# Attention layer: the last 15 key tiles, which have no score maxima to compute, get another split of columns between GpSimd and VectorE, lose the adjacency matmuls on TensorE, and the finished sums are turned before they are normalised

**Profiler page.** How to read it: one execution, slowest core, us unless ns; L and a number is a source line. 1 busy time by engine, 2 the same in 40 slices (tenths; PEclk the granted TensorE clock), 3 DMA queues, 4 the chain that set the end, 5 groups by cost and what they waited for, 6 DMA issues and landing times. The chain is left out here.

```text
span 400.0 us, 12261 instructions; the slowest of 8 cores (399.0 to 400.0 us)
## 1 busy us (share of the span) xinstructions
PE 390.3 (98%) x4614; PEld 206.3 (52%) x4614; DVE 376.4 (94%) x937; ACT 368.1 (92%) x636; POOL 328.7 (82%) x276
## 2 busy tenths in 40 slices
PE   7999989999999999999999999999999999999997
PEld 3665934554554544545455545454445454544454
DVE  8797999899999999999999999999999999999763
ACT  6868897799999999999999999999999999998871
POOL 4021465599999999999999999999999999999991
PEclk9899999999999999999999999999999999999999
DMA  5999437401010101010101010101010101010100
GB/s 149 274 350 332 138 85 154 99 20 37 17 42 12 39 14 36 16 40 12 41 12 40 12 42 13 40 13 40 13 40 13 41 12 44 18 42 13 29 2 10
DMA packets 25480, 23.94 MB, mean 60 GB/s; under 512 B 18735, under 2 KB 21977, under 8 KB 24910
## 3 DMA queue, kind: packets, MB, share of 16 engines
q1 hardware_dynamic: 25422, 23.16, 21.4%
HBM read 19.55 MB, written 3.51 MB: 58 GB/s over the span
## 5 line engine op out<-in xcount | busy, mean ns | idle before, releaser
L613 POOL TENSOR_TENSOR ring<-ring,adj_sb 124x698 f32<-124x698 f32 x176 | 296.2, 1688 | 14.1 <-ACT ring L809 5.9
L809 ACT ACTIVATE ring<-t_ps 124x842 f32<-124x842 f32 (+1 forms) x176 | 146.9, 835 | 0.1
L1382 PE MATMUL o_ps<-ring,v_sb 124*9 124x339 f32 (+4 forms) x1408 | 133.1, 450 | 1.1 <-DVE o_sb L1088 0.5
L1197 PE MATMUL s_ps<-k_ops,q_ops 63*64 63x422 f16 (+3 forms) x684 | 127.7, 438 | 0.6 <-DVE part_max L1060 0.5
L1051 DVE TENSOR_REDUCE part_max<-s_ps 128x1 f32<-128x510 f32 (+1 forms) x171 | 114.2, 668 | 1.1 <-PE s_ps L1197 0.9
L1351 PE MATMUL t_ps<-q_ops,k_ops 64*64 64x512 f16 (+1 forms) x880 | 114.6, 418 | 0.4
L1060 DVE CUSTOM_DVE_ANT_0 diff<-s_ps,diff 128x422 f32<-128x422 f32 (+1 forms) x171 | 101.3, 592 | 1.2 <-ACT diff L753 0.7
L753 ACT ACTIVATE diff<-s_ps 128x422 f32<-128x422 f32 (+1 forms) x171 | 90.5, 529 | 5.7 <-PE s_ps L1197 2.9
L1197 PEld LDWEIGHTS s_ps<-pair_ops,q_ops 63*64 63x64 f16 x342 | 31.7, 182 | 92.5 <-issue 83.5
L1197 PE MATMUL s_ps<-pair_ops,q_ops 63*64 63x422 f16 (+1 forms) x342 | 76.5, 444 | 0.5 <-ACT diff L753 0.4
L1351 PEld LDWEIGHTS t_ps<-q_ops,k_ops 64*64 64x64 f16 x880 | 53.7, 189 | 30.1 <-ACT ring L809 18.1
(11 more groups left out here) (208 smaller groups left out, 318.6 us busy)
## 6 DMA issues: line engine op xcount, KB each, us to landing
adj_sb<-in_adj_t SPq DMA_DIRECT2D x2, 2708.0 KB, 22.8
k_ops<-k_split SPq DMA_DIRECT2D x68, 42.3 KB, 2.0
q_ops<-q_split SPq DMA_DIRECT2D x32, 84.6 KB, 2.6
adj_sb<-in_adj_t SPq DMA_DIRECT2D x1, 2031.0 KB, 33.3
ring<-in_wqk SPq DMA_DIRECT2D x1, 1024.0 KB, 19.3
ring<-in_adj_mine SPq DMA_DIRECT2D x1, 1001.0 KB, 10.2
v_sb<-v_rows SPq DMA_DIRECT2D x17, 47.6 KB
o_cols<-o_sb SPq DMA_DIRECT2D x45, 11.9 KB
```

Of the source, the lines that this page charges most:

```text
L613: tt(probs[t][A, cols], probs[t][A, cols], adj[A, t, cols], ALU.mult).then_inc(pool_probs, 1)
L809: nc.scalar.activation(probs[i][A, first:EDGES[2]], pair_ps[A, first:EDGES[2]], ACT.Exp, scale=SCALE).then_inc(exp_done, 1)
L1197: ins = mm(out[side:side + SCORE_ROWS, :], keys[:, side:side + SCORE_ROWS], moving, start=True, stop=True)
L1382: ins = mm(o_ps[32 * c:32 * c + VROW, at:at + w], v_sb[b][0:ROWS, t * VROW:(t + 1) * VROW], probs[t][0:ROWS, c0:c0 + w], start=t == 0, sto ...
```

**Starting point.**

| what | value |
|---|---|
| time, median of 3 runs | 401.86 us (401.4 to 401.92) |
| profiled execution, its own time | 401.77 us |
| its span in the profile, slowest core | 400.0 us (all cores 399.0 to 400.0) |
| granted clock of TensorE | 0.996 to 1.0 |
| busy share of the span | TensorE 98%, VectorE 94%, ScalarE 92%, GpSimd 82% |
| 340 to 360 us, 20.00 us: busy | TensorE 19.92, VectorE 19.91, ScalarE 19.93, GpSimd 19.19 |
| 384 to 388 us, 4.00 us: busy | TensorE 4.00, VectorE 2.73, ScalarE 2.87, GpSimd 3.95 |
| first exponential of the 15 last tiles starts | 362.45 us |
| last `weighted_sum` starts | 391.86 us |
| sums of slice 15 copied from PSUM; first use of the rows fetched back | 373.78 us, 380.10 us |

**Computes.**

```python
h = jnp.maximum(_layernorm(x), 0.0)
x = x + _L0_gnn_ref(h, adj, L0_gnn_weight, L0_gnn_bias)   # a hyperbolic graph layer, small
h = jnp.maximum(_layernorm(x), 0.0)
# attention layer: x (1354, 128), adj (1354, 1354), D = 128, H = 8
q = (h @ Wq.T).reshape(d, n, H)        # d = 128 slices, n = 1354 nodes
k = (h @ Wk.T).reshape(d, n, H)
v = (h @ Wv.T).reshape(d, n, H)
a = jnp.einsum('dnh,dmh->dnm', q, k) * d ** -0.5
a = softmax(a + adj + adj, axis=2)
out = jnp.einsum('dnm,dmh->dnh', a, v).reshape(n, H * d)
return x + out @ Wo.T
```

**Modification.** It acts on the last 15 tiles. GpSimd multiplies columns 0 to 512 and VectorE the other 842, which lie in two adjoining PSUM banks, of `t_ps` and `s_ps` by turns (`quiet_rest`). The adjacency matmuls are gone there; so that the product can cover columns 698 to 842 too, VectorE adds the two f16 halves of 11 of the tiles (`whole_scores`) and ScalarE takes the exponential (`whole_exp`), once for each tile of adj. ScalarE's exponentials are cut 512 and 842 where they were 512, 330 and 512. The finished sums are transposed first, in two parts of four heads with the row of ones beside the first; the reciprocal and the normalisation then work on PSUM. The lag falls in iterations 0, 2 and 4, the multiplications by Wo stand one in each of iterations 5 to 12, and four of those of the second part stand ahead of the last `weighted_sum`.

```diff
...
 QUARTER = BANK // D
 ROW_BANKS = [(b, QUARTER * b, min(QUARTER, TILES - QUARTER * b)) for b in range(-(-TILES // QUARTER))]
 LAST_LAG = 2
+CATCH_UP = (0, 2, 4)
 QUIET = (HEADS - 1) * TILES - LEAD
 OUT_ROWS = [HALF, LAST_BLOCK - HALF]
 EARLY_ROWS = 64
-NORM_HEADS = 2
-NORMS = H // NORM_HEADS
 LAST_QUIET = HEADS * TILES - QUIET
-RECIP_AT = (0, 9)
-NORM_AT = (1, 10)
-TURN_AT = (3, 12)
-LOW_AT = ((5, 7), (13, LAST_QUIET))
-HIGH_AT = ((6, 8), (14, LAST_QUIET))
-WEIGH_AT = (10, 11, 12, 13, 14, 14, LAST_QUIET, LAST_QUIET)
+TURN_SLOT = 96
+TURN_AT = ((1, 2), (9, 12))
+TURNS = ((0, 1, 2, 3, H), (4, 5, 6, 7))
+NORM_AT = ((2, 3), (9, 12))
+LOW_AT = ((2, 3), (10, 13))
+HIGH_AT = ((3, 4), (11, 14))
+WEIGH_AT = (5, 6, 7, 8, 9, 10, 11, 12)
 TURN_HEADS = H // 2
 LATE_BLOCK = (D + (HEADS - 2) * N) // D
 
...
 
 def lag_at(g):
 
-    return max(LAST_LAG, LAG - max(0, g - QUIET + 1))
+    return LAG - sum(g - QUIET >= k for k in CATCH_UP)
 
 
 def sums_beside(h, i):
...
         o_edge = sb("o_edge", [VROW, EDGE])
         o_last = sb("o_last", [P, SLOTS * D])
         last_sum = sb("last_sum", [P, 4, SLOTS])
+        recip_turned = sb("recip_turned", [P, 2, HALF])
         last_normed = sb("last_normed", [P, H, 4 * SLOTS])
 
 
 
         o_rows = [sb(f"o_rows{i}", [P, VROW, D]) for i in range(2)]
-        recip_sum = sb("recip_sum", [P, 2, D])
         o_t = sb("o_t", [P, H, MINE])
         y_rows = mine_sup
 
         s_ps = ps("s_ps", [P, 4, BANK])
         t_ps = ps("t_ps", [P, 3, BANK])
         o_ps = ps("o_ps", [P, BANK])
-        turn_ps = s_ps[:, 0:2, :].rearrange("p b (h r) -> p (b h) r", r=D)
-        Y_PARTS = [(0, slice(0, HALF), s_ps[:, 2, 0:D]), (1, slice(0, EARLY_ROWS), t_ps[:, 1, 0:D]), (1, slice(EARLY_ROWS, HALF), s_ps[:, 3, 0:D])]
+        turn_ps = [[s_ps[:, b, 0:4 * TURN_SLOT].rearrange("p (h r) -> p h r", r=TURN_SLOT) for b in banks] for banks in ((0, 1), (1, 1))]
+        sum_ps = [s_ps[:, b, 4 * TURN_SLOT:5 * TURN_SLOT] for b in range(2)]
+        Y_PARTS = [(0, slice(0, HALF), s_ps[:, 0, 0:D]), (1, slice(0, EARLY_ROWS), s_ps[:, 2, 0:D]), (1, slice(EARLY_ROWS, HALF), s_ps[:, 3, 0:D])]
 
         pair_ps = t_ps[:, 0:2, :].rearrange("p b c -> p (b c)")
         third_ps = [t_ps[:, 2, :], s_ps[:, 3, :]]
+        rest_ps = [a[:, b:b + 2, :].rearrange("p b c -> p (b c)")[:, 0:N - BANK] for a, b in ((t_ps, 1), (s_ps, 2))]
         proj_bank = [t_ps[:, b, :] for b in range(3)] + [o_ps[:]] + [s_ps[:, b, :] for b in range(3)]
         dot_ps = o_ps[:, 0:TILES]
         adj_ps = s_ps[:, 3, :]
...
...
 
         def pool_queries(h, i):
 
-            return POOLW_LAST if (h, i) == (HEADS, TILES - 1) else ADDED_AT
+            return ADDED_AT if after_tile(h, i) else BANK
 
         def tile_before(h, i):
 
...
             before = tile_before(h, i)
             return after_tile(*before) if before else FIRST_MAXIMA[-1]
 
-        def quiet_before(h, i):
-
-            return max(0, (h - 1) * TILES + i - QUIET)
+        def quiet_rest(h, i):
+
+            return rest_ps[((h - 1) * TILES + i - QUIET) % 2]
+
+        def whole_at(k):
+
+            return (k + QUIET) % TILES if 0 <= k < TILES else None
 
 
         def placing(h, g):
...
 
                 act.wait_ge(o_pads_set, 2)
                 act.wait_ge(wo_loaded, 32)
-                act.wait_ge(o_turned, 2 * i + p + 1)
+                act.wait_ge(normed, 2 * i + p + 1)
                 n, at, heads = OUT_ROWS[i], LEADROWS + i * HALF, slice(TURN_HEADS * p, TURN_HEADS * (p + 1))
-                nc.scalar.activation(o_t[:, heads, at:at + n], turn_ps[:, heads, 0:n], ACT.Copy, scale=earlier_sb[:, 1:2]).then_inc(o_t_low, 1)
+                nc.scalar.activation(o_t[:, heads, at:at + n], turn_ps[i][p][:, :, 0:n], ACT.Copy, scale=earlier_sb[:, 1:2]).then_inc(o_t_low, 1)
 
             def copy_turned_at(k):
 
...
                                              ACT.Exp, scale=SCALE).then_inc(exp_done, 1)
 
 
+            def whole_exp(k):
+
+                t = whole_at(k)
+                if t is not None:
+                    act.wait_ge(whole_scored, k + 1)
+                    nc.scalar.activation(adj[A, t, ADDED_AT:EDGES[2]], adj_score[k % 2][A, :], ACT.Exp, scale=SCALE).then_inc(whole_ready, 1)
+
             for h in range(1, HEADS + 1):
                 for i in range(TILES):
                     if h >= 2:
...
                         for stored in qk_stored:
                             for w in range(3):
                                 act.wait_ge(stored[w], 16)
-                    first = 0
-                    if not after_tile(h, i):
-                        first = EDGES[1]
-                        act.wait_ge(first_ready, quiet_before(h, i) + 1)
-                        nc.scalar.activation(probs[i][A, 0:first], pair_ps[A, 0:first], ACT.Exp, scale=SCALE).then_inc(first_done, 1)
                     act.wait_ge(shifted_ready, parts_before(h) + 2 * i + 1)
-                    nc.scalar.activation(probs[i][A, first:EDGES[2]], pair_ps[A, first:EDGES[2]], ACT.Exp, scale=SCALE).then_inc(exp_done, 1)
                     if after_tile(h, i):
+                        nc.scalar.activation(probs[i][A, 0:EDGES[2]], pair_ps[A, 0:EDGES[2]], ACT.Exp, scale=SCALE).then_inc(exp_done, 1)
                         relu_diff(*after_tile(h, i))
-                    act.wait_ge(shifted_ready, parts_before(h) + 2 * i + 2)
-                    third = third_ps[(h * TILES + i) % 2][A, 0:EXP_COLS[2][1]]
-                    nc.scalar.activation(third, third, ACT.Exp, scale=SCALE).then_inc(exp_done, 1)
+                        act.wait_ge(shifted_ready, parts_before(h) + 2 * i + 2)
+                        rest = third_ps[(h * TILES + i) % 2][A, 0:EXP_COLS[2][1]]
+                    else:
+                        nc.scalar.activation(probs[i][A, 0:BANK], t_ps[A, 0, :], ACT.Exp, scale=SCALE).then_inc(exp_done, 1)
+                        act.wait_ge(shifted_ready, parts_before(h) + 2 * i + 2)
+                        rest = quiet_rest(h, i)[A]
+                        if (h, i) == (HEADS, TILES - 1):
+                            nc.scalar.activation(rest[:, 0:BANK], rest[:, 0:BANK], ACT.Exp, scale=SCALE).then_inc(side_ready, 1)
+                            rest = rest[:, BANK:]
+                    nc.scalar.activation(rest, rest, ACT.Exp, scale=SCALE).then_inc(exp_done, 1)
+                    whole_exp((h - 1) * TILES + i + 1 - QUIET)
                     copy_turned_at((h - 1) * TILES + i - QUIET)
 
-            copy_turned_at(LAST_QUIET)
             act.wait_ge(tile_summed, sums_before(HEADS + 1))
             act.wait_ge(edge_added, 1)
             nc.scalar.activation(o_last[:], o_ps[:, 0:SLOTS * D], ACT.Copy).then_inc(sums_copied, 1)
...
                     dve.wait_ge(neg_max_placed[b], placed_of(h - 2))
                 nc.vector.tensor_reduce(neg_max[b][:, 0:n], part_max[b][:, 0:n, :], AX_X, ALU.max, negate=True).then_inc(neg_max_ready, 1)
 
-            def side_product(h, t):
-
-                dve.wait_ge(exp_done, parts_before(h) + 2 * t + 1)
-                cols = slice(POOLW_LAST, ADDED_AT)
-                tt(probs[t][A, cols], probs[t][A, cols], adj[A, t, cols], ALU.mult).then_inc(side_probs, 1)
-
-            def third_product(h, t):
-
+            def rest_product(h, t):
+
+                if after_tile(h, t):
+                    dve.wait_ge(exp_done, parts_before(h) + 2 * (t + 1))
+                    c0, w = EXP_COLS[2]
+                    tt(probs[t][A, c0:c0 + w], third_ps[(h * TILES + t) % 2][A, 0:w], adj[A, t, c0:c0 + w], ALU.mult).then_inc(vec_probs, 1)
+                    return
+                k, rest = (h - 1) * TILES + t - QUIET, quiet_rest(h, t)[A]
+                dve.wait_ge(whole_ready, min(k + 1, TILES))
+                done = 0
+                if (h, t) == (HEADS, TILES - 1):
+                    done = BANK
+                    dve.wait_ge(side_ready, 1)
+                    tt(probs[t][A, BANK:2 * BANK], rest[:, 0:BANK], adj[A, t, BANK:2 * BANK], ALU.mult).then_inc(side_probs, 1)
                 dve.wait_ge(exp_done, parts_before(h) + 2 * (t + 1))
-                c0, w = EXP_COLS[2]
-                tt(probs[t][A, c0:c0 + w], third_ps[(h * TILES + t) % 2][A, 0:w], adj[A, t, c0:c0 + w], ALU.mult).then_inc(vec_probs, 1)
+                tt(probs[t][A, BANK + done:N], rest[:, done:], adj[A, t, BANK + done:N], ALU.mult).then_inc(vec_probs, 1)
+
+            def whole_scores(k):
+
+                t = whole_at(k)
+                if t is None:
+                    return
+                if k >= 2:
+                    dve.wait_ge(whole_ready, k - 1)
+                elif k == 0:
+                    dve.wait_ge(adj_split, TILES)
+                tt(adj_score[k % 2][A, :], adj_halves[A, t, 0:ADDED], adj_halves[A, t, ADDED:2 * ADDED], ALU.add).then_inc(whole_scored, 1)
 
             def copy_sums(h):
                 dve.wait_ge(tile_summed, sums_before(h + 1))
...
 
             def recip_sums(i):
 
```

(121 more changed lines are left out.)

**Estimate beforehand.** The prediction took TensorE, the fullest engine, as the bound, needing about 25 us in the last 15 tiles; 401.86 less 2.0 (sooner last weighted sum) and 0.3 (moved products with Wo) gave about 399.5 us, between 397.4 and 401.4.

**Outcome.** Run time stayed within half a per cent, up by 0.31%.

| | before | after |
|---|---|---|
| time, median of 7 runs | 401.69 us | 403.06 us |
| ratio, 95% interval | | 1.0031 (1.0021 to 1.0041) |
| span of the profiled execution | 400.0 us | 401.2 us |
| VectorE busy, 360 to 392 us (sum of eight stretches) | 25.4 us | 29.4 us |
| first exponential of the 15 last tiles starts | 362.45 | 363.13 (+0.68) |

The kernel became slower by 0.3%. One of the seven executions of the kernel after, 421.51 us with a granted clock of 0.85 to 0.89 on four of its cores, is left out of the ratio. Up to 361 us the two traces lie within 0.1 us of each other; the five steps add up to +1.28 us.

A forecast was written before the change was run, and what follows sets the result against it.

The forecast's parts named there:

- 11 additions of about 0.2 us: Last 15 tiles, on VectorE: 11 additions at about 0.2 us each, part of what VectorE pays.
- no engine other than TensorE exceeds roughly 23 us: Last 15 tiles: every other engine stays at roughly 23 us or less, while TensorE needs about 25.
- Two alternating areas allow one tile in 1.5 us, more in the first iterations: Last 15 tiles: scores, exponentials and product, about 3.0 us together, alternate over two areas; early iterations slower through VectorE's maxima and TensorE's lag.
- TensorE's scores without adjacency: Last 15 tiles: dropping adjacency, 288 of 1642 columns streamed in 0.68 us, saves TensorE 0.12 us per tile, 1.8 in all.
- GpSimd's product: Last 15 tiles: at 512 columns it should take about 1.28 us, which takes GpSimd out of the race.
- VectorE's product of 842 columns: Last 15 tiles: about 1.1 us per tile at 685 ns per 512 columns, 6 us more in all.
- the 2 us forecast for the whole stage: End of the last 15 tiles: the last weighted sum should start 2 us sooner, near 389.8.
- the forecast 1.6 to 1.7: Late in the stage of the last 15 tiles: 1.6 to 1.7 us expected per tile.
- The 0.3 us for products with Wo placed ahead of the last weighted sum: End of the kernel: moving four products with Wo out of the way of the last transpositions gives 0.3 us more.
- The strongest way to the other side: Last 15 tiles: VectorE's finishing work delays next scores and ScalarE; 0.2 us lost per tile gives 402.8 us; slower: 0.06.

**Why the prediction was wrong.**

The forecast was 399.5 us, between 397.4 and 401.4, faster with a chance of 0.84; measured were 403.06 us against 401.69, slower by 0.31% (0.21 to 0.41). The step that failed first is the term "11 additions of about 0.2 us" on VectorE.

The table gives two stretches of the last 15 tiles, from the start of one 512-column exponential to that of another. The cores of a kernel agree within 0.1 us, save one core without the additions that waited for a transfer.

| kernel | first to fifth | fifth to fifteenth |
|---|---|---|
| before | 7.67 us | 19.07 us |
| after | 9.10 us | 18.55 us |
| additions on VectorE, one operand in PSUM | 8.77 us | 17.55 us |
| additions on GpSimd, second part turned one iteration later | 8.50 us | 17.32 us |
| no additions, no short exponentials | 8.28 us | 17.23 us |

**The main cause is the addition of the two f16 halves on VectorE, most of all its wait for GpSimd.** The forecast priced the 11 additions at about 0.2 us each, 2.2 us. In the kernel after they took 0.24 to 1.33 us, 7.16 us in all, because both operands lie in SBUF: one that came up during a product of GpSimd ended 0.16 us behind it (377.96 and 378.12; 379.67 and 379.84). The 842-column product stands behind the addition in VectorE's queue, and it empties the area for the scores of the tile after next. The forecast's "no engine other than TensorE exceeds roughly 23 us" failed with it: from the first of these exponentials to the last weighted sum VectorE is busy 27.5 of 30.3 us. With the additions moved to GpSimd and nothing left out, the ratio to the kernel before fell from 1.0031 to 0.9984, 1.9 us. With the additions left on VectorE, as many and as wide, but with one operand in PSUM, they took 0.31 us at most, and the two stretches together fell from 27.65 to 26.32 us: the wait alone is 1.3 us. The other 0.5 us, down to 25.82, is VectorE's own time for them. Two limits of this split: the additions of that run stood ahead of the products instead of behind them, and its measured time fell by only 0.8 us, to a ratio of 1.0012 (0.9996 to 1.0027, against 1.0021 to 1.0041 for the kernel after), with single cores that took longer in several executions.

One addition also delays the start of the stage: it stands ahead of VectorE's product at 361.73 (361.25 in the kernel before), and the first scores, which wait for that product now, push the first exponential from 362.45 to 363.13.

**"Two alternating areas allow one tile in 1.5 us, more in the first iterations" missed the first four tiles.** (The areas are the two in PSUM that take the 842 columns by turns.) The bound itself fits: the shortest step of the kernel after is 1.48 us. But in the kernel before, the scores of the first two areas went ahead as soon as ScalarE had emptied them; in the kernel after, all scores of a tile stand behind VectorE's product two tiles back, while VectorE still finishes maxima and works the reciprocal and the normalisations. From the first to the fifth tile it took 9.10 us against 7.67. Of these 1.43 us, 0.6 are again the additions on VectorE (8.50 with them on GpSimd) and 0.2 more go with the additions and their exponentials altogether (8.28). With the additions on GpSimd, letting the scores of the first 512 columns go ahead took 0.42 us off this stretch, 8.48 to 8.06. By these figures some 0.2 us are left, an estimate, as no run had both; they were not taken apart.

**The lengths of single instructions held.** TensorE's scores without adjacency took 0.55 us instead of 0.68 (0.12 less was forecast), GpSimd's product 1.28 us (forecast 1.28), VectorE's product of 842 columns 1.03 (forecast 1.1). Without the additions the ten late steps took 17.23 us against 19.07, 1.8 us less, which is about the 2 us forecast for the whole stage; an iteration with one product with Wo took about 1.7 us, the upper end of the forecast 1.6 to 1.7.

**The 0.3 us for products with Wo placed ahead of the last weighted sum were there and were paid for.** The end behind the last weighted sum is 0.31 us shorter, but with the four products put back, that sum starts 0.26 us sooner (393.19 against 393.45; 0.33 us counted from the last exponential), and the time is the same within the noise (402.93 us).

**A gain of pace ran into a transfer.** With the additions on GpSimd, TensorE waited up to 1.4 us for rows fetched back from DRAM; with the second part turned one iteration later, no core waited and the ratio went from 0.9984 to 0.9972 (the intervals touch). The forecast had no such term; in the kernel after it plays no part, as no core waits there. Without the additions one core of eight waited 1.6 us in the same place.

The strongest way to the other side was named rightly: finishing work and additions on VectorE delay the next scores. Slower by over 0.2% was given a chance of 0.06, with the additions priced by their width and not by what holds their operands. Its price of 402.8 us is close to the 403.06 measured by luck in part: 0.2 us on each of 15 tiles are 3.0 us, which on top of 399.5 give 402.5.

**What to carry to other kernels.**

Before a small instruction with both operands in SBUF is put on VectorE beside a GpSimd that multiplies all the time, price it at up to the whole length of GpSimd's instruction, and look at what stands behind it in VectorE's queue; one operand in PSUM, or the same work on GpSimd itself, avoided the wait here. The kernel before held the sign: four normalisations of 256 columns from SBUF took 1349 ns in the mean, a product of 512 columns with one operand in PSUM 685 ns. When areas are merged so that one product frees them together, the scores of all of them wait for the slowest engine: check the first iterations, where that engine still has other work. And where iterations get shorter, look again at every transfer whose use was placed by counting iterations.

**What the runs showed of the hardware.**

- A VectorE addition of 124x144 with both operands in SBUF took 0.24 to 0.30 us with GpSimd idle or at the very start or end of a product, and up to 1.33 us when it came up inside one; with one operand in PSUM 0.24 to 0.31 us, whatever GpSimd did. GpSimd's products of 512 columns stayed at 1.27 to 1.29 us.
- The normalisation of the kernel before, 91x256 with all operands in SBUF, varies in the same way, from 1.07 to 1.60 us, under a GpSimd that multiplied nearly without a gap. The normalisation after, 128x364 in PSUM, took 0.53 us both times. There the change gained; that the SBUF form waited too was not tried by itself.
- The same addition on GpSimd took 0.46 to 0.48 us, hardly twice VectorE's, and without a wait.
